# Turning six more blocks of a Chebyshev graph kernel with 32x32 squares and SBUF transfers

## The chip, the cores and the metric

One core of one Trainium2 chip. The metric is the device time of one execution in microseconds (us). Before the change the median of three runs is 973.4 us, from 973.2 to 974.09.

## What is computed

With x of 4096 x 128 and a sparse-valued but densely stored matrix adj of 4096 x 4096, all in 32-bit floats:

```
A' = alpha*adj + (1-alpha)*I ; deg = rowsum(A')
x1 = layernorm(x + relu((A' x / deg) W^T + b))
T0 = x1, T1 = adj T0, Tk = 2 adj T(k-1) - T(k-2)          k = 2..4
out = layernorm(x1 + sum_k c_k Tk theta_k)
```

The kernel evaluates the sum by a backward recurrence, so that it multiplies by adj five times: once in the graph layer and four times in the polynomial. These are the five sweeps, s = 0 to 4.

## The kernel before, in words

**Blocks, pieces, rows.** adj is cut into 8 x 8 blocks of 512 x 512, and a block into two pieces of 512 KB (128 partitions x 1024 floats x 2 halves of depth). A "row" g (0 to 39) is one block row of one sweep; sweep s has rows 8s to 8s+7, and every other sweep goes through them backwards. Loads of pieces go into the 8 slots of `raw`, all from SyncE's queue (SP, line 353), in one fixed order.

**Two products of one load.** In all sweeps but the last, a piece whose column block has its next vector ready is used twice: for this sweep (called "cur", product c) and for the sweep after it (called "next", product n, two pieces later, `LAG`). That needs the vector block that the row just before has made, already transposed and split. In the first sweep a row has its 16 pieces, and 2(g) of them are also used ahead.

**Split products.** A piece is split into a high part by ScalarE (`a_hi`, line 422) and a low part by VectorE (`a_lo`, line 553), four pieces ahead of their use (`AHEAD`) into 7 slots, and each product is six matmuls on TensorE (lines 806 to 808, in two halves). Some pieces of the first sweep are used directly (line 791, two slow matmuls). In the first sweep VectorE also adds most pieces into `col_sum` (line 539), which gives the degrees; some of these additions are done by accumulating transfers that GpSimd's queue issues.

**Closing a row.** When a row's products are done, VectorE joins them (`joined`). In the first sweep a chain follows: "deg" and "w" (matmuls on TensorE for the degrees and the dense layer, `layer0_rows` on VectorE, line 625), "dev" and "rstd", "norm" (ScalarE, line 435, writes x1 into `nat`), "turn" (x1's transpose, into `yt`, which held x in rows until then) and "first" (x1 times theta, line 873, which makes the vector block of the next sweep; its high part by ScalarE at line 502, its low part by VectorE at line 645). In the middle sweeps 1 to 3 the chain is "turn" alone, or "turn" and "land".

**The order written out.** `plan_order` (line 105) makes one list of products and stages, and TensorE, VectorE and ScalarE each walk through the same list, each waiting on semaphores only. A stage is put in at so many products after its row's last product (the numbers of `CLOSING`, line 163), first in, first out, and earlier where a product needs it. When a list entry "cur i" comes up, ScalarE and VectorE split piece i+4, and TensorE multiplies piece i.

**Two ways to transpose a 128 x 512 block.** On TensorE: four transposes into `p_turn` (`turn`, line 842), and ScalarE copies out. By squares: VectorE turns the 32x32 squares of the block with one instruction (line 753), and SP issues 16 SBUF-to-SBUF transfers of 16 KB, which put the squares in their places (`move_squares`, line 323). They count up the semaphore `landed`, and ScalarE then makes the high part (line 505). `by_queue(g)` (line 100) picks the rows for the second way: rows 2 to 6 of each middle sweep, 15 in all. SP takes up `move_squares(g)` when it comes to load number last(g) + 13 (line 340), that is ahead of all later loads, and waits there until VectorE has turned the squares.

```
i == steps[g]["last"] + RAW_SLOTS + AHEAD + 1        # L340, SP
stages = [(1, "turn"), (9, "land")]                   # L146, rows by queue
[(0, "deg"), (4, "w"), (6, "dev"), (7, "rstd"), (11, "norm"), (15, "turn"), (19, "first")]   # L164, first sweep
```

Of the kernel before, what the change touches and what calls it, by code (L numbers as in the profile page):

```python
# [12 lines left out]
P = 128  # L13
# [85 lines left out]

def by_queue(g):  # L100

    return NB <= g < (SWEEPS - 1) * NB and 2 <= g % NB <= NB - 2


def plan_order(pieces, steps):

    made_by = {(st["s"] + 1, st["n"]): st["g"] for st in steps}
    order, closing, lagging = [], [], []
    pos = 0

    def made(g):
        return ("first" if steps[g]["s"] == 0 else "land" if by_queue(g) else "turn", g)

    def close(key):
        while closing and made(key) in [it for _, it in closing]:
            order.append(closing.pop(0)[1])

    def emit(kind, h):
        nonlocal pos
        pc = pieces[h]
        j = pc["s"] + (kind == "next")
        if j >= 1:
            g = made_by[(j, pc["m"])]  # L130
            if kind == "cur" and made(g) in [it for _, it in closing]:
                while lagging:
                    emit("next", lagging.pop(0))
            close(g)
        while closing and closing[0][0] <= pos:
            order.append(closing.pop(0)[1])
        order.append((kind, h))
        pos += 1
        if kind == "cur" and h == steps[pc["g"]]["last"]:
            g = pc["g"]  # L140
            if pc["s"] == 0:
                stages = CLOSING_FIRST if g == 0 else CLOSING_LAST if g == NB - 1 else CLOSING[0]
            elif g == len(steps) - 1:
                stages = [(0, "tail")]
            elif by_queue(g):
                stages = [(1, "turn"), (9, "land")]  # L146
            else:
                stages = CLOSING[2 if pc["s"] == SWEEPS - 1 else 1]
            closing.extend((pos + d, (stage, g)) for d, stage in stages)

    for h, pc in enumerate(pieces):
        emit("cur", h)
        if pc["twice"]:
            lagging.append(h)
        while lagging and lagging[0] <= h - LAG:
            emit("next", lagging.pop(0))
    order += [it for _, it in closing]
    return order
# [8 lines left out]
]  # L167


CLOSING_FIRST = [(0, "deg"), (4, "w"), (6, "dev"), (7, "rstd"), (9, "norm"), (12, "turn"), (14, "first")]  # L170
CLOSING_LAST = [(0, "deg"), (1, "w"), (1, "dev"), (1, "rstd"), (1, "norm"), (4, "turn"), (5, "first")]


def graph_layers(nc, a_pieces, x_nat, x_t, alpha, w_t, b, theta, out):
# [32 lines left out]
    queue_at = {g: k for k, g in enumerate(queue_rows)}  # L207

    turned_due = {g: sum(1 for q in range(g + 1) if q not in queue_at) for g in range(len(steps))}
    tail = range(len(pieces) - TAIL, len(pieces))  # L210

    with ExitStack() as ctx:
# [75 lines left out]
            return slice(n * BLK + t * P, n * BLK + (t + 1) * P)  # L288


        squares, tiles = nat[:, 0, :], nat[:, 1, :]
        SQ = 32

        def t4(t):
            return slice(t * P, (t + 1) * P)
# [25 lines left out]
        @block.sync  # L321
        def _(sp):
            def move_squares(g):

                k = queue_at[g]
                sp.wait_ge(squares_turned, k + 1)
                if k == 0:
                    sp.wait_ge(turned, turned_due[NB])
                else:
                    sp.wait_ge(v_lo_ready, queue_rows[k - 1] + 1)  # L330
                for p in range(P // SQ):
                    for c in range(P // SQ):
                        sp.dma_start(
                            tiles[c * SQ:(c + 1) * SQ, :].rearrange("i (t f) -> i t f", t=MT)[:, :, p * SQ:(p + 1) * SQ],
                            squares[p * SQ:(p + 1) * SQ, :].rearrange("i (t n) -> i t n", t=MT)[:, :, c * SQ:(c + 1) * SQ],
                        ).then_inc(landed, 16)

            for i, pc in enumerate(pieces):
                for g in queue_rows:
                    if i == steps[g]["last"] + RAW_SLOTS + AHEAD + 1:  # L340
                        move_squares(g)
                if i >= RAW_SLOTS:
                    old = pieces[i - RAW_SLOTS]
                    if old["s"] == 0 and not old["queued"]:
                        sp.wait_ge(summed, in_sum[i - RAW_SLOTS])
                    if old["direct"]:
                        sp.wait_ge(direct_used, old["at"] + 1)
                    else:
                        sp.wait_ge(hi_ready, old["at"] + 1)
                        sp.wait_ge(lo_ready, old["at"] + 1)  # L350
                if pc["g"] == 0 and pc["part"] == 0:
                    sp.dma_start(yt[:, col(pc["m"])], x_nat[pc["m"]]).then_inc(x_in[pc["m"]], 16)
                sp.dma_start(raw[:, i % RAW_SLOTS, :], a_pieces[pc["n"], pc["m"], pc["part"]]).then_inc(raw_in[i % RAW_SLOTS], 16)
                if i == 4:
                    sp.dma_start(al[:, 0:1], alpha.to_broadcast([P, 1])).then_inc(al_in, 16)
                if i == 8:
                    sp.dma_start(wt[:], w_t).then_inc(w_in, 16)
                    sp.dma_start(bb[:], b.to_broadcast([P, P])).then_inc(b_in, 16)
                    sp.dma_start(th[:], theta).then_inc(th_in, 16)
                if pc["s"] == 0 and i == steps[pc["g"]]["first"] + 9:  # L360

                    sp.dma_start(vt[:, 0, col(pc["n"])], x_t[pc["n"]]).then_inc(xt_in[pc["n"]], 16)
            for q in range(2):
                t = TPH * q + 1
                sp.wait_ge(tile_dve, q + 1)
                sp.dma_start(out[steps[LAST]["n"], :, t, :], nat[:, ln_index(LAST) % 2, t4(t)]).then_inc(tile_stored, 16)
# [42 lines left out]
        def _(act):  # L409
# [54 lines left out]
            for kind, i in order:  # L464
# [26 lines left out]
                elif kind == "norm":  # L491
# [2 lines left out]
                    normalise(q, p_out[q % 2])  # L494
                    act.wait_ge(nat_ready, MT * (q + 1))
                    act.dma_start(out[n], nat[:, q % 2, :].rearrange("p (t f) -> p t f", t=MT)).then_inc(stored[q % 2], 16)
                elif kind == "turn" and s == 0:
                    act.wait_ge(turned, turned_due[g])
                    nc.scalar.copy(yt[:, col(n)], p_turn[:]).then_inc(vt_copied, 1)
                elif kind == "first":  # L500
                    act.wait_ge(first_done, g + 1)
                    nc.scalar.activation(v_hi[:, 1, col(n)], p_first[:], ACT.Copy).then_inc(v_hi_ready, 1)
                elif kind == "land":
                    act.wait_ge(landed, 16 * (P // SQ) ** 2 * (queue_at[g] + 1))
                    nc.scalar.activation(v_hi[:, (s + 1) % 2, col(n)], tiles, ACT.Copy).then_inc(v_hi_ready, 1)  # L505
                elif kind == "turn" and s < SWEEPS - 1 and g not in queue_at:
                    act.wait_ge(turned, turned_due[g])
                    nc.scalar.activation(v_hi[:, (s + 1) % 2, col(n)], p_turn[:], ACT.Copy).then_inc(v_hi_ready, 1)
# [5 lines left out]
        def _(dve):  # L514
# [97 lines left out]
            def layer0_rows(g):  # L612
# [6 lines left out]
                    dve.wait_ge(b_in, 16)  # L619
                if g >= 1:  # L620
                    dve.wait_ge(nat_ready, MT * g)
                if g >= 2:
                    dve.wait_ge(turned, g - 1)
                for t in range(MT):
                    ins = nc.vector.scalar_tensor_tensor(out=rows[:, t4(t)], in0=p_rows[:, t4(t)],
                                                         scalar=deg[:, 3, t:t + 1], in1=bb[:], op0=ALU.mult, op1=ALU.add)
# [75 lines left out]
            for kind, i in order:  # L702
# [41 lines left out]
                elif kind == "rstd":  # L744
                    inverse_deviation(ln_index(g))
                elif kind == "turn" and g in queue_at:
                    k, s, n = queue_at[g], steps[g]["s"], steps[g]["n"]
                    dve.wait_ge(joined, g + 1)
                    if k == 0:
                        dve.wait_ge(turned, turned_due[NB])  # L750
                    else:
                        dve.wait_ge(landed, 16 * (P // SQ) ** 2 * k)
                    nc.vector.transpose(squares, vt[:, s % 2, col(n)]).then_inc(squares_turned, 1)
                elif kind in ("first", "land") or kind == "turn" and g >= NB:
                    split_v_lo(g)

        @block.tensor
        def _(pe):
# [55 lines left out]
            def add_term(g):  # L814

                s, n = steps[g]["s"], steps[g]["n"]
                pe.wait_ge(vt_copied, n + 1)
                nc.tensor.matmul(cur_bank(g)[:], th[:, SWEEPS - 1 - s, :], yt[:, col(n)], start=True, stop=False)  # L818

            def project(g):  # L820
# [21 lines left out]
            def turn(g):  # L842

                s, n = steps[g]["s"], steps[g]["n"]
                if s == 0:
                    pe.wait_ge(nat_ready, MT * (g + 1))
                    if g >= 1:
                        pe.wait_ge(vt_copied, g)
                else:
                    pe.wait_ge(joined, g + 1)  # L850
                    if g == NB:
                        pe.wait_ge(vt_copied, NB)
                    elif g <= FINAL:
                        pe.wait_ge(v_lo_ready, g)
                    elif g == FINAL + 1:
# [9 lines left out]
            def first(g):  # L865
# [2 lines left out]
                    pe.wait_ge(theta_ready, 1)  # L868
                else:
                    pe.wait_ge(v_lo_ready, g)  # L870
                pe.wait_ge(vt_copied, g + 1)
                for t in range(MT):
                    ins = nc.tensor.matmul(p_first[:, t4(t)], yt[:, tile(n, t)], th[:, K - 1, :], start=True, stop=True)  # L873
                ins.then_inc(first_done, 1)
# [85 lines left out]
```

## Time and profile before

| | us |
|---|---|
| median of three runs | 973.4 |
| the profiled execution, its own time | 973.92 |
| its span, first to last instruction | 972.1 |
| TensorE busy | 956.1 (98%) |
| VectorE busy | 685.3 (70%) |
| ScalarE busy | 444.2 (46%) |

A matmul's row in the trace holds its pipelined duration, so overlapping ones add up to more than the time that passed; the chain of waits counts only the time by which each moved the end. Times in rows are from the span's start. In this text cN is the product of piece N for its own sweep and nN the one for the sweep ahead; the last pieces of rows 4, 5, 6, 9, 17 are 79, 95, 111, 135, 205.

### The profile page before, as it was taken

The numbers are of one execution on the slowest core, as the hardware profiler recorded it, in microseconds if no ns is written. First come the engines' busy times: TensorE is split into PE (matmuls) and PEld (weight loads), VectorE is DVE, ScalarE is ACT, GpSimd is POOL, SyncE is SP. The second block draws the span as 40 slices with busy tenths as digits, with TensorE's granted clock in tenths as the row PEclk, the third lists the DMA queues.
The fourth block names the chain that finished last, engine by engine and source line by source line (L and its number), as shares of the span: only waits on it lengthen the run. The fifth ranks groups of instructions, "written<-read, shape, count | busy, mean of one in ns | idle before, by whom it ended". The sixth has DMA issues, their size and how long they took to land.

```text
span 972.1 us, 12796 instructions
## 1 busy us (share of the span) xinstructions
PE 956.1 (98%) x4130; PEld 747.7 (77%) x4130; DVE 685.3 (70%) x831; ACT 444.2 (46%) x519; POOL 33.0 (3%) x32
## 2 busy tenths in 40 slices
PE   7999999999999999999999999999999999999997
PEld 3456777888887788888878888887788888877786
DVE  5999999899986565455466565555665555478986
ACT  1134445455455444444354444344444344357874
POOL 0111112010000000000000000000000000000000
PEclk9999999999999999999999999999999999999999
DMA  9998998987564656765765665765656764769992
GB/s 343 406 348 267 306 310 286 300 289 248 185 216 157 196 189 226 265 227 159 258 197 187 251 223 155 269 224 175 219 189 227 260 214 143 274 218 319 401 384 106
DMA packets 104127, 238.56 MB, mean 245 GB/s; under 512 B 42112, under 2 KB 46464, under 8 KB 104064
## 3 DMA queue, kind: packets, MB, share of 16 engines
q1 hardware_dynamic: 97632, 226.86, 66.8%
q0 software_dynamic: 2448, 8.91, 4.1%
q10 hardware_dynamic: 3984, 1.97, 0.7%
q8 instruction: 36, 0.59, 0.3%
q14 instruction: 27, 0.22, 0.1%
HBM read 231.67 MB, written 2.10 MB: 240 GB/s over the span
## 4 chain that ended last, share of the span: by engine, by line
PE 92%; DVE 4%; DMA 2%; ACT 1%; issue 1%; SPq 0%; DVEq 0%; ACTq 0%
PE p_cur L806 17%; PE p_cur L808 17%; PE p_cur L807 17%; PE p_next L806 10%; PE p_next L808 10%; PE p_next L807 10%; PE p_cur L791 5%; PE p_cur L818 3%; DMA raw<-a_pieces 2%; DVE col_sum L547 2%; PE p_turn L862 1%; PE p_first L873 1%; PE p_rows L828 1%; PE p_deg L839 1%; ACT a_hi L422 1%
## 5 line engine op out<-in xcount | busy, mean ns | idle before, releaser
L553 DVE TENSOR_TENSOR a_lo<-raw,a_hi 128x1024 fp32r<-128x1024 f32 x368 | 442.6, 1225 | 196.9 <-ACT a_hi L422 191.0
L422 ACT ACTIVATE a_hi<-raw 128x1024 fp32r<-128x1024 f32 x368 | 377.2, 1054 | 296.5 <-PE p_next L808 259.0
L806 PE MATMUL p_cur<-a_hi,v_hi 128*128 128x512 f32 x722 | 298.5, 413 | 0.7 <-issue 0.6
L808 PE MATMUL p_cur<-a_hi,v_lo 128*128 128x512 f32 x722 | 281.8, 390 | 0.0
L807 PE MATMUL p_cur<-a_lo,v_hi 128*128 128x512 f32 x722 | 281.3, 390 | 0.0
L806 PE MATMUL p_next<-a_hi,v_hi 128*128 128x512 f32 x448 | 179.1, 400 | 1.2 <-DVE v_lo L645 1.1
L808 PE MATMUL p_next<-a_hi,v_lo 128*128 128x512 f32 x448 | 174.6, 390 | 0.0
L807 PE MATMUL p_next<-a_lo,v_hi 128*128 128x512 f32 x448 | 174.5, 389 | 0.0
L806 PEld LDWEIGHTS p_cur<-a_hi,v_hi 128*128 128x128 f32 x722 | 135.6, 188 | 37.4 <-issue 11.2
L807 PEld LDWEIGHTS p_cur<-a_lo,v_hi 128*128 128x128 f32 x722 | 135.7, 188 | 35.3 <-issue 8.9
L808 PEld LDWEIGHTS p_cur<-a_hi,v_lo 128*128 128x128 f32 x722 | 135.5, 188 | 29.0
L539 DVE TENSOR_TENSOR col_sum<-col_sum,raw 128x1024 f32<-128x1024 f32 x79 | 99.9, 1264 | 0.9
L806 PEld LDWEIGHTS p_next<-a_hi,v_hi 128*128 128x128 f32 x448 | 84.1, 188 | 21.2 <-issue 4.4
L807 PEld LDWEIGHTS p_next<-a_lo,v_hi 128*128 128x128 f32 x448 | 84.2, 188 | 18.8 <-issue 1.9
L808 PEld LDWEIGHTS p_next<-a_hi,v_lo 128*128 128x128 f32 x448 | 84.1, 188 | 17.8
L791 PE MATMUL p_cur<-raw,yt 128*128 128x512 f32 x192 | 88.6, 604 | 6.1 <-DMA raw<-a_pieces 6.1
L791 PEld LDWEIGHTS p_cur<-raw,yt 128*128 128x128 f32 x192 | 36.1, 193 | 43.7 <-issue 32.9
L547 DVE TENSOR_TENSOR col_sum<-col_sum,raw 128x1024 f32<-128x1024 f32 x28 | 34.3, 1224 | 4.7 <-DMA raw<-a_pieces 2.6
L645 DVE TENSOR_TENSOR v_lo<-nat,v_hi 128x512 fp32r<-128x512 f32 x15 | 10.4, 693 | 37.4 <-ACT v_hi L505 37.4
L505 ACT ACTIVATE v_hi<-nat 128x512 fp32r<-128x512 f32 x15 | 9.5, 632 | 52.7 <-DMA nat<-nat 52.7
L818 PE MATMUL p_cur<-yt,th 128*128 128x512 f32 x62 | 31.9, 596 | 1.2 <-DVE vt L580 0.8
L442 ACT ACTIVATE vt<-p_next 128x512 f32<-128x512 f32 x14 | 8.4, 598 | 41.9 <-PE p_next L808 41.9
(107 smaller groups left out, 335.3 us busy)
## 6 DMA issues: line engine op xcount, KB each, us to landing
raw<-a_pieces SPq DMA_DIRECT2D x416, 512.0 KB, 5.3
col_sum<-a_pieces POOLq DMA_DIRECT2D x17, 512.0 KB, 7.3
nat<-nat SPq DMA_DIRECT2D x240, 16.0 KB, 1.9
yt<-x_nat SPq DMA_DIRECT2D x8, 256.0 KB, 9.8
vt<-x_t SPq DMA_DIRECT2D x8, 256.0 KB, 7.4
out<-nat ACTq DMA_DIRECT2D x7, 256.0 KB, 7.4
th<-theta SPq DMA_DIRECT2D x1, 320.0 KB, 10.8
out<-nat SPq DMA_DIRECT2D x2, 64.0 KB, 1.6
```

What stands on the lines that cost most here:

```text
L422: nc.scalar.activation(a_hi[:, slot(i), :], raw[:, i % RAW_SLOTS, :], ACT.Copy).then_inc(hi_ready, 1)
L539: nc.vector.tensor_tensor(acc, acc, raw[:, i % RAW_SLOTS, :], ALU.add).then_inc(summed, 1)
L547: nc.vector.tensor_tensor(acc, acc, raw[:, i % RAW_SLOTS, :], ALU.add).then_inc(summed, 1)
L553: nc.vector.tensor_tensor(a_lo[:, slot(i), :], raw[:, i % RAW_SLOTS, :], a_hi[:, slot(i), :].bitcast(F32), ALU.subtract).then_inc(lo_ready, 1)
L645: nc.vector.tensor_tensor(v_lo[:, (s + 1) % 2, col(n)], src, v_hi[:, (s + 1) % 2, col(n)].bitcast(F32), ALU.subtract).then_inc(v_lo_ready, 1)
L791: ins = nc.tensor.matmul(bank[:], yt[:, tile(m, pc["part"] * PT + t)], raw_tile(h, t), start=starts and t == 0, stop=ends and t == PT - 1)
L806: nc.tensor.matmul(bank[:], vh, hi, start=starts and t == 0, stop=False)
L807: nc.tensor.matmul(bank[:], vh, lo, start=False, stop=False)
L808: ins = nc.tensor.matmul(bank[:], vl, hi, start=False, stop=ends and t == PT - 1)
L818: nc.tensor.matmul(cur_bank(g)[:], th[:, SWEEPS - 1 - s, :], yt[:, col(n)], start=True, stop=False)
L828: ins = nc.tensor.matmul(p_rows[:, t4(t)], zt[:, t4(t)], wt[:], start=True, stop=True)
L839: ins = nc.tensor.matmul(p_deg[:, t:t + 1], half_sum[:, t4(t)], ones[:], start=True, stop=True)
```

## The change

Rows 4, 5 and 6 of the first sweep, and the second row of each middle sweep (rows 9, 17 and 25), are turned by squares and transfers too: 21 rows instead of 15. In the first sweep the squares are turned in the free half of `nat`, and the transfers write straight into `yt`, so ScalarE's copy (line 499) goes as well; TensorE waits for `landed` ahead of "first". There "turn" stands at 13 and "first" at 23 products after the row's last, in place of 15 and 19, and SP takes up the transfers at load last(g) + 21. Waits and counts follow.

```
-    return NB <= g < (SWEEPS - 1) * NB and 2 <= g % NB <= NB - 2
+    return g < (SWEEPS - 1) * NB and (1 if g >= NB else NB // 2) <= g % NB <= NB - 2
...
+                if by_queue(g):
+                    stages = CLOSING_QUEUED
...
+CLOSING_QUEUED = [(0, "deg"), (4, "w"), (6, "dev"), (7, "rstd"), (11, "norm"), (13, "turn"), (23, "first")]
...
+    copied_due = {g: sum(1 for q in range(g + 1) if q not in queue_at) for g in range(NB)}
...
-        squares, tiles = nat[:, 0, :], nat[:, 1, :]
+        tiles = nat[:, 1, :]
+        def squares(g):
+            return nat[:, (g + 1) % 2 if g < NB else 0, :]
+        def wait_moved(eng, g):
+            eng.wait_ge(landed, 16 * (P // SQ) ** 2 * (queue_at[g] + 1))
+        def wait_turned_x(eng, n):
+            if n in queue_at:
+                wait_moved(eng, n)
+            else:
+                eng.wait_ge(vt_copied, copied_due[n])
...
                 sp.wait_ge(squares_turned, k + 1)
-                if k == 0:
-                    sp.wait_ge(turned, turned_due[NB])
+                if g < NB:
+                    sp.wait_ge(pre_ready, g + 1)
+                elif queue_rows[k - 1] < NB:
+                    sp.wait_ge(turned, turned_due[NB - 1])
                 else:
                     sp.wait_ge(v_lo_ready, queue_rows[k - 1] + 1)
+                dst = yt[:, col(g)] if g < NB else tiles
...
-                            tiles[c * SQ:(c + 1) * SQ, :].rearrange("i (t f) -> i t f", t=MT)[:, :, p * SQ:(p + 1) * SQ],
-                            squares[p * SQ:(p + 1) * SQ, :].rearrange("i (t n) -> i t n", t=MT)[:, :, c * SQ:(c + 1) * SQ],
+                            dst[c * SQ:(c + 1) * SQ, :].rearrange("i (t f) -> i t f", t=MT)[:, :, p * SQ:(p + 1) * SQ],
+                            squares(g)[p * SQ:(p + 1) * SQ, :].rearrange("i (t n) -> i t n", t=MT)[:, :, c * SQ:(c + 1) * SQ],
...
-                    if i == steps[g]["last"] + RAW_SLOTS + AHEAD + 1:
+                    if i == steps[g]["last"] + RAW_SLOTS + AHEAD + (9 if g < NB else 1):
...
-                elif kind == "turn" and s == 0:
+                elif kind == "turn" and s == 0 and g not in queue_at:
                     act.wait_ge(turned, turned_due[g])
                     nc.scalar.copy(yt[:, col(n)], p_turn[:]).then_inc(vt_copied, 1)
...
-                if g >= 2:
-                    dve.wait_ge(turned, g - 1)
+                if g - 1 in queue_at:
+                    wait_moved(dve, g - 1)
+                elif g >= 2:
+                    dve.wait_ge(turned, turned_due[g - 2])
...
                 elif kind == "turn" and g in queue_at:
+                    if k > 0:
+                        wait_moved(dve, queue_rows[k - 1])
+                    if g < NB:
+                        dve.wait_ge(nat_ready, MT * (g + 1))
+                        if g - 1 not in queue_at:
+                            dve.wait_ge(turned, turned_due[g - 1])
+                        nc.vector.transpose(squares(g), nat[:, g % 2, :]).then_inc(squares_turned, 1)
                     else:
...
                         dve.wait_ge(joined, g + 1)
+                        nc.vector.transpose(squares(g), vt[:, s % 2, col(n)]).then_inc(squares_turned, 1)
...
             def first(g):
-                pe.wait_ge(vt_copied, g + 1)
+                wait_turned_x(pe, g)
```

## Rows read from the trace of the kernel before

**Rows 1.** The page: TensorE's busy time; VectorE and the DMA engines in 40 slices, tenths.

```profile
PE 956.1 (98%) x4130; PEld 747.7 (77%) x4130; DVE 685.3 (70%) x831; ACT 444.2 (46%) x519; POOL 33.0 (3%) x32
...
DVE  5999999899986565455466565555665555478986
...
PEclk9999999999999999999999999999999999999999
DMA  9998998987564656765765665765656764769992
```

**Rows 2.** The page: the chain that ended last, by engine.

```profile
PE 92%; DVE 4%; DMA 2%; ACT 1%; issue 1%; SPq 0%; DVEq 0%; ACTq 0%
```

**Rows 3.** Windows: busy time of PE, PEld, DVE, ACT, POOL, clock, DMA share, GB/s.

```profile
183.00:297.00 114.00, 114.00 (x534) 94.65 (x533) 106.19 (x134) 57.06 (x71) 8.95 (x6) 1.00 0.72 232
```

**Rows 4.** Groups by line: the transposes on TensorE.

```profile
L862 PE MATMUL p_turn<-ident,vt 128*128 128x128 f32 x48 | 7.2, 272 | 0.0
```

**Rows 5.** The chain from 183 to 300 us: start, duration, what.

```profile
197.14 0.44 PE p_turn L862 x4
...
203.04 0.89 PE p_first L873 x8
...
212.11 0.79 PE p_deg L839 x8
...
218.49 0.89 PE p_rows L828 x8
...
240.28 0.89 PE p_first L873 x8
...
259.80 0.89 PE p_rows L828 x8
...
281.59 0.89 PE p_first L873 x8
```

**Rows 6.** VectorE's timeline from 197 to 277 us: start, duration, what.

```profile
197.62 1.22 DVE L553 TENSOR_TENSOR a_lo<-raw,a_hi 128x1024 fp32r<-128x1024 f32 x1
...
220.63 1.12 DVE L625 SCALAR_TENSOR_TENSOR nat<-p_rows,deg,bb 128x128 f32<-128x128 f32 x4
...
231.96 1.22 DVE L553 TENSOR_TENSOR a_lo<-raw,a_hi 128x1024 fp32r<-128x1024 f32 x1
...
234.23 1.22 DVE L553 TENSOR_TENSOR a_lo<-raw,a_hi 128x1024 fp32r<-128x1024 f32 x1
...
260.91 1.12 DVE L625 SCALAR_TENSOR_TENSOR nat<-p_rows,deg,bb 128x128 f32<-128x128 f32 x4
...
274.47 1.22 DVE L553 TENSOR_TENSOR a_lo<-raw,a_hi 128x1024 fp32r<-128x1024 f32 x1
```

**Rows 7.** Timelines of VectorE, SP's queue and ScalarE: row 18 turned by squares.

```profile
515.85 0.71 DVE L753 STREAM_TRANSPOSE nat<-vt 128x512 f32<-128x512 f32 x1
...
516.59 10.65 SPq L333 DMA_DIRECT2D nat<-nat  x16
...
528.51 0.63 ACT L505 ACTIVATE v_hi<-nat 128x512 fp32r<-128x512 f32 x1 [3.64 <-DMA nat<-nat]
...
529.18 0.69 DVE L645 TENSOR_TENSOR v_lo<-nat,v_hi 128x512 fp32r<-128x512 f32 x1 [2.62 <-ACT v_hi L505]
```

**Rows 8.** The transfers of line 333, time from issue to landing, all 240.

```profile
DMA to landing us min/median/max: 1.8/1.9/4.7
```

**Rows 9.** Timelines of VectorE and TensorE around rows 9 and 17.

```profile
321.98 1.22 DVE L553 TENSOR_TENSOR a_lo<-raw,a_hi 128x1024 fp32r<-128x1024 f32 x1 [0.31 <-ACT a_hi L422]
...
334.18 0.39 PE L806 MATMUL p_next<-a_hi,v_hi 128*128 128x512 f32 x1
...
502.17 1.23 DVE L553 TENSOR_TENSOR a_lo<-raw,a_hi 128x1024 fp32r<-128x1024 f32 x1 [0.31 <-ACT a_hi L422]
...
517.56 0.39 PE L806 MATMUL p_next<-a_hi,v_hi 128*128 128x512 f32 x1
```

**Rows 10.** The loads of line 353 issued from 183 to 240 us, to landing.

```profile
DMA to landing us min/median/max: 3.2/4.9/8.3
```

**Rows 11.** Waits: who waited for whom; us in total, times, longest.

```profile
ACT a_hi L422 <- PE p_next L808: 259.0, 157, 2.6
```

More of the change, by code:

```diff
@@ L503, in _ @@
                 elif kind == "land":
-                    act.wait_ge(landed, 16 * (P // SQ) ** 2 * (queue_at[g] + 1))
+                    wait_moved(act, g)
                     nc.scalar.activation(v_hi[:, (s + 1) % 2, col(n)], tiles, ACT.Copy).then_inc(v_hi_ready, 1)
@@ L747, in _ @@
                     k, s, n = queue_at[g], steps[g]["s"], steps[g]["n"]
-                    dve.wait_ge(joined, g + 1)
-                    if k == 0:
-                        dve.wait_ge(turned, turned_due[NB])
-                    else:
-                        dve.wait_ge(landed, 16 * (P // SQ) ** 2 * k)
-                    nc.vector.transpose(squares, vt[:, s % 2, col(n)]).then_inc(squares_turned, 1)
+                    if k > 0:
[5 more added lines that the diff above has]
+                        nc.vector.transpose(squares(g), nat[:, g % 2, :]).then_inc(squares_turned, 1)
+                    else:
+                        if queue_rows[k - 1] < NB:
+                            dve.wait_ge(turned, turned_due[NB - 1])
+                        dve.wait_ge(joined, g + 1)
+                        nc.vector.transpose(squares(g), vt[:, s % 2, col(n)]).then_inc(squares_turned, 1)
                 elif kind in ("first", "land") or kind == "turn" and g >= NB:
@@ L816, in add_term @@
                 s, n = steps[g]["s"], steps[g]["n"]
-                pe.wait_ge(vt_copied, n + 1)
+                wait_turned_x(pe, n)
                 nc.tensor.matmul(cur_bank(g)[:], th[:, SWEEPS - 1 - s, :], yt[:, col(n)], start=True, stop=False)
@@ L847, in turn @@
                     if g >= 1:
-                        pe.wait_ge(vt_copied, g)
+                        pe.wait_ge(vt_copied, copied_due[g - 1])
                 else:
@@ L851, in turn @@
                     if g == NB:
-                        pe.wait_ge(vt_copied, NB)
+                        pe.wait_ge(vt_copied, copied_due[NB - 1])
                     elif g <= FINAL:
```

## The prediction

> **What bounds the kernel now.** I read the page first: TensorE is busy 98% of the span, and the granted clock reads 9 in every slice, so it is at its upper level throughout; VectorE reads 9 for most of the first third, and the DMA engines fall from 9 to between 5 and 8 after the first 250 us [rows 1]. The chain that ended last then says whose work sets the end: TensorE has 92% of it, VectorE 4% [rows 2]. Between 183 and 297 us, where three of the changed rows close, TensorE has no idle time, while VectorE is busy 106.19 of 114 us [rows 3]. So what leaves TensorE's queue is won, every wait put into it is lost, and VectorE has little room there. ScalarE waits for TensorE's "next" products because the split slots are full [rows 11]: splitting is paced by TensorE and can't make up for a pause of it.
>
> **What goes.** The change takes six groups of four transposes off TensorE. One such matmul reads 272 ns [rows 4], but they overlap: a group moves the chain by 0.44 us [rows 5]. I take 0.44, since the chain counts what the end feels: 6 x 0.44 = 2.6 us won. The Trainium skill, "TensorE: Matmul & The Clock Gate", section on PE-mode transpose, has about 275 ns for one 128x128 transpose in a kernel. The trace agrees for the single matmul (272 ns [rows 4]), but by that figure for each of 24 the gain would be an estimated 6.6 us, and the sum below 4 us lower. Three copies by ScalarE go too, worth nothing: ScalarE is the one that waits [rows 11].
>
> **What a turn by squares takes.** Row 18 shows it [rows 7]. VectorE's transpose takes 0.71 us and ends at 516.56; SP starts at once, its 16 issues take 10.65 us, and ScalarE gets the landed tile at 528.51, which is 11.95 after the transpose ended. Row 10, the first such row, has 11.67 from SP's start by the same reading. I use 11.8. From ScalarE's start to the end of VectorE's low part is another 1.36 us (529.18 + 0.69 - 528.51) [rows 7]. TensorE doesn't work on any of this, but it reaches a place in its list where it needs the result. For each of the six rows I compare the two times. A pair of half products, "a position" below, is six matmuls; from the end of "first" at 203.93 to "deg" at 212.11 there are six positions [rows 5], 1.363 us each.
>
> **First sweep, row 4.** TensorE needs `landed` at its "first", which moves from position 19 to 23, behind four more products (n89, c92, c93, c94), and it no longer has the turn: 203.04 + 4 x 1.363 - 0.44 = 208.05 [rows 5]. VectorE's turn stands behind c88, so behind the low part of piece 92 (four ahead), which ends at 197.62 + 1.22 = 198.84 [rows 6]. VectorE is thus some 5 us behind the place that TensorE has in the list at position 13 (about 194). It turns from 198.84 to 199.55; SP has by then issued load 99 (its slot came free with piece 91) and waits. Landed at 199.55 + 11.8 = 211.35: **TensorE waits 3.3 us**, and with the 0.44 the row costs 2.9.
>
> **Row 5.** "first" comes at 240.28 + 5.45 - 0.44 = 245.29 in old times [rows 5], and 2.9 later through row 4: 248.15. How much later is VectorE? Its `layer0_rows` needs the dense layer's matmuls, which ended at 218.49 + 0.89 = 219.38 [rows 5], and began at 220.63 [rows 6]; with TensorE 2.9 later they end at 222.2, so VectorE is 1.6 later. The turn stands behind the low part of piece 106, 231.96 + 1.22 = 233.18 [rows 6]; plus 1.6 and 0.71 gives 235.5. Here SP isn't there yet: load 115 is ahead of the transfers and needs piece 107 added and split, which takes 2.27 more (235.45 is the end of that split [rows 6]), and the issue 0.35. So SP starts at 238.1, and the tile is there at 249.9: **1.75 us** of waiting, and TensorE stands at 2.9 + 1.75 - 0.44 = 4.2 behind.
>
> **Row 6.** "first" at 281.59 + 5.45 - 0.44 = 286.6 [rows 5], plus 4.2: 290.8. The dense layer ended at 260.69 [rows 5] and VectorE took it up at 260.91 [rows 6], so VectorE is now 4.0 later. Turn behind piece 122: 274.47 + 1.22 + 4.0 = 279.7 [rows 6], end 280.4, then one piece and one load as in row 5 (2.6): 283.0, landed at 294.8. **4.0 us** of waiting. The first sweep then ends 4.2 + 4.0 - 0.44 = 7.8 us later. It is carried on in full, since nothing but TensorE's work lies between and the sweep's closing chain starts from its last product. VectorE's three turns (0.71 each) lie in the waits.
>
> **Second row of the second sweep (row 9).** The result is needed at n138. Before, row 9 turned on TensorE, and n138 began at 334.18 [rows 9]; without that turn it is 333.74. VectorE turns behind the split of piece 140, 321.98 + 1.22 = 323.2 [rows 9]: turned at 323.9, landed at 335.7, low part ready at 337.1. **3.4 us** of waiting, 2.9 net. What queues behind it: row 10's turn, transfers and landing start some 5 us later, since SP waits for `v_lo_ready` of row 9. They are needed at n146, 14 positions behind n138 (19 us), and take 14, so that is covered; ScalarE, which waits at "land" in front of its splits, has four pieces in hand.
>
> **Rows 17 and 25.** Here the rows' own order gives two more positions: n210 began at 517.56 [rows 9], now 517.12. Turn behind 502.17 + 1.23 = 503.4 [rows 9]: 504.1, landed 515.9, low part 517.3. A wait of about 0.15, so 0.3 us is won in each (row 25 has the same spacing), 0.6 together. If their cover is short by half a microsecond, they cost nothing and win nothing.
>
> **SP's queue.** Each set holds the loads behind it for some 10.6 us. In row 4, load 100 is issued at about 210 instead of 198.9, lands in 4.9 us at the median and 8.3 at most [rows 10], and VectorE adds piece 100 from about 217. That is covered at the median and 1 us late at the worst. In row 5 the held load is wanted some 11 us after its issue, in row 6 only in the next sweep. I take nothing for this.
>
> **Sum:** 7.8 + 2.9 - 0.6 = 10.1 us. The profiled execution had 973.92, so it goes to 984.0; it stands 0.5 above the median of 973.4, and I predict 983.5.
>
> **Bounds.** Downward: with every landing at the shortest seen (11.67 for a set) the four large waits shrink by little, but if VectorE reaches each turn one split (1.22 us [rows 6]) earlier than I read, they shrink by 4 x 1.3 with it, to about +5; that gives 978, and a little less if both hold. Upward: a last transfer that lands in 4.7 instead of 1.9 us [rows 8] costs 2.8 in each first-sweep row, 8.4 in all, 992. No stretch in these rows shows TensorE idle for 3 us in the middle of its work, so what its clock does after such a pause isn't priced; that too lies upward.
>
> **Rivals.** *All six are hidden, 970.8.* The place is TensorE's wait for `landed` ahead of "first" and for the low part ahead of n138; the point from which it decides is a landing at or before 208.05 and 333.74. For it speaks that 10 positions (13.6 us) lie between turn and first, more than the 12.5 of a set. Against it: VectorE's place, 5 us behind in row 4, and SP one piece behind in rows 5 and 6. It then wins the 2.6: 8 in 100. *The first sweep is hidden, the second is not.* If VectorE keeps nearer to TensorE in the first sweep than I read, its three rows win 1.3 and row 9 still costs 2.9: -1.3 + 2.9 - 0.6 = +1.0, 974.4, no change. Against it are the same rows: 5 in 100. *The transfers land late in the first sweep.* There they share the DMA engines with loads and with GpSimd's accumulating transfers, at a share of 0.72 [rows 3], where the 15 sets of before ran in quieter stretches. Up to +8.4 on top, 992, likely half: 987.5 and up, 10 in 100. The Trainium skill, "DMA: Bandwidth & Descriptors", section on queues, rings and completion order, says that a semaphore's increment lands only after all earlier writes of that DMA engine, across its queues. By that rule a set in the first sweep would wait for 512 KB transfers in flight, which is this rival; with 4.7 us at most over 240 transfers [rows 8] the trace so far shows it at most mildly. That the edit doesn't do what it says I exclude: the planner's rule gives the six rows as described, only "land" of row 9 is pulled ahead to n138.
>
> **Chances.** The forecast has 77 in 100. This kernel's measurement tells about 0.2% (1.9 us) from no change: faster means under 971.5, only the first rival; same is the second one and a little from two waits misread at once. Faster 0.08, same 0.05, slower 0.87. The range reaches from 976 (the downward bound with row 9 half hidden) to 990 (two thirds of the late landing) and leaves out both rivals below it and the worst of the third.
>
> **What would show it.** In the profile after: 24 fewer transposes in the groups; TensorE waiting for transfers at line 873 three times, about 3.3, 1.8 and 4.0 us, and at line 806 once, 3.4 us, with at most a few tenths at rows 17 and 25; SP's sets starting at about 199.6 in row 4, 0.05 after the squares, but 2.6 after them in rows 5 and 6; VectorE's busy time up by 4.3 us (six turns of 0.71). The forecast is wrong if those waits are missing (first rival), if the landing after SP's start is well over 11.8 (third), or if VectorE or ScalarE instead of a transfer is what TensorE waits for.

## The result: 20 us slower, twice the forecast

The changed kernel takes 993.94 us (median of 4 runs, 991.62 to 994.9) against 973.75 us before: a ratio of 1.020, 95% interval 1.0188 to 1.0212. I had forecast slower, by 10.1 us, within a range of 976 to 990. The direction held, and the place and length of each wait nearly did; the size did not.

The page of the changed kernel, its first two parts and the chain:

```profile
span 993.1 us, 12853 instructions
...
PE 963.0 (97%) x4106; PEld 751.4 (76%) x4106; DVE 689.4 (69%) x837; ACT 442.1 (45%) x516; POOL 32.9 (3%) x32
...
PEclk9999999989998999999999999999999999999999
...
PE 83%; DVE 6%; SPq 4%; issue 2%; DMA 2%; ACT 1%; DVEq 0%; ACTq 0%
```

24 transposes are gone from TensorE (4130 to 4106) and VectorE is busy 4.1 us longer (six turns by squares), both as forecast. TensorE's share of the chain falls from 92% [rows 2] to 83%, and SP's queue, which had none, has 4%: the 16 issues of a set now stand on the path. And PEclk isn't 9 in every slice any more, as it was [rows 1]. TensorE's waits, who waited for whom, us, times, longest:

```profile
PE p_first L903 <- DMA yt<-nat: 10.8, 3, 4.3
...
PE p_next L836 <- DVE v_lo L669: 4.1, 2, 3.0
```

The second row is 3.0 us at row 9, plus one of 1.1 us that the kernel before has as well. TensorE's timeline has them one by one (start, duration, what, idle before):

```profile
213.51 2.04 PE L903 MATMUL p_first<-th,yt 128*128 128x128 f32 x8 [4.34 <-DMA yt<-nat]
...
255.18 1.52 PE L903 MATMUL p_first<-th,yt 128*128 128x128 f32 x8 [2.44 <-DMA yt<-nat]
...
301.91 2.05 PE L903 MATMUL p_first<-th,yt 128*128 128x128 f32 x8 [4.00 <-DMA yt<-nat]
...
354.36 0.47 PE L836 MATMUL p_next<-a_hi,v_hi 128*128 128x512 f32 x1 [3.03 <-DVE v_lo L669]
```

Rows 4, 5, 6 and 9: 13.8 us in all, where I had 3.3, 1.75, 4.0 and 3.4, together 12.5. What I had not counted is in the duration of the first rows: eight small matmuls that took 1.05 us before now take 2.04. The windows around row 4 show why (us; busy time and count of PE, PEld, DVE, ACT, POOL; granted clock; DMA share; GB/s):

```profile
206.00:208.00 2.00, 2.00 (x10) 1.65 (x10) 2.00 (x3) 2.00 (x3) 1.65 (x1) 1.00 0.20 28
208.00:210.00 2.00, 1.17 (x6) 0.63 (x4) 2.00 (x2) 0.15 (x1) 1.16 (x2) 1.00 0.18 26
210.00:212.00 2.00, 0.00 (x0) 0.00 (x0) 2.00 (x3) 0.00 (x0) 0.00 (x0) 0.85 0.88 248
212.00:214.00 2.00, 0.49 (x2) 0.52 (x3) 2.00 (x2) 0.00 (x0) 0.83 (x1) 0.50 0.79 213
214.00:216.00 2.00, 2.00 (x10) 1.90 (x9) 0.18 (x1) 0.41 (x1) 0.03 (x1) 0.50 0.97 348
216.00:218.00 2.00, 2.00 (x6) 1.52 (x6) 1.77 (x2) 0.19 (x1) 0.00 (x0) 0.50 1.02 315
218.00:220.00 2.00, 2.00 (x13) 1.74 (x11) 0.74 (x2) 1.06 (x1) 0.00 (x0) 0.95 1.00 256
```

While TensorE stands still, its granted clock falls from 1.00 to 0.50, that is from 2.4 to 1.2 GHz, and it is still there for 4.7 us after work has begun again: 6 matmuls fall between 216 and 218, and 10 between 206 and 208. All four pauses have such a stretch behind them. In rows 4 and 6 the clock falls in the pause; in rows 5 and 9 it falls only 0.6 and 0.4 us after TensorE has started again. Row 5, whose pause ends at 255.18:

```profile
254.00:256.00 2.00, 0.82 (x6) 0.85 (x7) 0.21 (x1) 0.00 (x0) 0.00 (x0) 0.94 0.48 75
256.00:258.00 2.00, 2.00 (x8) 1.71 (x7) 0.63 (x1) 1.26 (x2) 0.00 (x0) 0.50 0.99 381
258.00:260.00 2.00, 2.00 (x7) 1.57 (x7) 1.69 (x3) 0.29 (x1) 0.00 (x0) 0.71 1.02 418
```

**The sum.** I take TensorE's lag behind the trace of before at the first matmuls that both kernels have in common after each row. It was 1.2 us before any changed row, grew by 6.3 at row 4, 3.9 at row 5, 6.1 at row 6 and 4.4 at row 9 (each with its saved turn taken off), and shrank by 0.4 to 0.5 at rows 17 and 25: 21.0, the difference of the two spans (993.1 and 972.1). Pauses 13.8, turns saved -2.6, start 1.2; **the 8.6 us that remain are the lower clock**: 2.4, 1.9, 2.5 and 1.9. The 1.2 us of the start are no effect of the change: in this execution the first load lands 0.24 later, and the first 36 matmuls, which no edit touches, take 18.01 us instead of 17.23. The profiled execution is also the longest of the four (994.9).

### The profile page after: what moved, and what is told of

The parts are those of the page before. It is cut to its first block, busy times and chain, and to the rows that moved or that the text cites. A ratio compares the mean times of both kernels' runs of the same rounds, so it can differ in the third digit from the quotient of the medians.

```text
span 993.1 us, 12853 instructions
## 1 busy us (share of the span) xinstructions
PE 963.0 (97%) x4106; PEld 751.4 (76%) x4106; DVE 689.4 (69%) x837; ACT 442.1 (45%) x516; POOL 32.9 (3%) x32
## 4 chain that ended last, share of the span: by engine, by line
PE 83%; DVE 6%; SPq 4%; issue 2%; DMA 2%; ACT 1%; DVEq 0%; ACTq 0%
PE p_cur L836 15%; PE p_cur L838 15%; PE p_cur L837 15%; PE p_next L836 9%; PE p_next L838 9%; PE p_next L837 9%; PE p_cur L821 5%; SPq L355 4%; PE p_cur L848 3%; DMA raw<-a_pieces 2%; DVE col_sum L561 2%; DVE col_sum L569 1%; DVE a_lo L575 1%; PE p_first L903 1%; ACT a_hi L444 1%
## 5 line engine op out<-in xcount | busy, mean ns | idle before, releaser
L836 PEld LDWEIGHTS p_cur<-a_hi,v_hi 128*128 128x128 f32 x722 | 136.6, 189 | 37.9 <-issue 11.2
L669 DVE TENSOR_TENSOR v_lo<-nat,v_hi 128x512 fp32r<-128x512 f32 x18 | 12.5, 692 | 47.0 <-ACT v_hi L527 47.0
```

The lines of the kernel that those rows point to most:

```text
L669: nc.vector.tensor_tensor(v_lo[:, (s + 1) % 2, col(n)], src, v_hi[:, (s + 1) % 2, col(n)].bitcast(F32), ALU.subtract).then_inc(v_lo_ready, 1)
L836: nc.tensor.matmul(bank[:], vh, hi, start=starts and t == 0, stop=False)
```

## The experiments

Two theories went into them. **P:** TensorE pauses for late transfers, and the clock falls in the pauses. **Q:** the sets disturb the first sweep as such: small transfers, SP's loads held behind them, VectorE's extra work. A third, R, says that the lower clock comes from something else than the pauses. The kernel before was timed again beside each group of runs; its medians there are 974.75 and 973.98, and each ratio is to the one beside it.

### Where the loss sits: two halves, and the sets without the waits

One line picks the rows (`by_queue`). The first has rows 9, 17 and 25 alone of the added ones:

```
+    return NB <= g < (SWEEPS - 1) * NB and 1 <= g % NB <= NB - 2
```

> Theory P (TensorE pauses for late transfers, and its granted clock falls in each pause): only row 9 pauses, 3.0 us, with 1.9 us of lower clock behind it, and three turns are saved (1.3 us): +3.5 us against before, so about 977. Theory Q (the sets disturb the first sweep by traffic, held loads and VectorE's turns, and the middle is harmless): about 0 to -1.3.

Measured: 977.36 us against 974.75, ratio 1.0036 (1.0023 to 1.0048), which is 2.6 us by the medians and 3.5 by the ratio. That is near P's number, but not by P's sum: the profiled execution pauses for 3.17 us at row 9 and keeps its clock (rows further down), so the 1.9 us of lower clock are not in it, and its start was 1.4 us late by chance. The second has rows 4, 5 and 6 alone:

```
+    return g < (SWEEPS - 1) * NB and (2 if g >= NB else NB // 2) <= g % NB <= NB - 2
```

> Both theories: the rest of the loss. P: pauses of about 4.3, 2.5 and 3.8 us, each with 1.7 to 2.7 us of lower clock, less 1.3: +16 us, 990. Q: all of the +20.

Measured: 990.39 against 974.75, ratio 1.0163 (1.0148 to 1.0179). By the ratios the halves are 3.5 and 15.9 us, 19.4 of the 20. The third keeps the kernel before, with TensorE's turns and places, and for rows 4 to 6 does the squares and transfers beside them, 16 from `nat` into a free part of `vt` (`move_extra`):

```
+                stages = stages[:5] + [(13, "extra")] + stages[5:]
+                    nc.vector.transpose(nat[:, (g + 1) % 2, :], nat[:, g % 2, :]).then_inc(squares_extra, 1)
+                    if i == steps[g]["last"] + RAW_SLOTS + AHEAD + 9:
+                        move_extra(g)
```

> The kernel before, with the squares and transfers of rows 4 to 6 done as well, into a place that nobody reads, while TensorE still turns these rows and waits for none of it. P: 0 to +1.5 us. Q: most of the +16, as the loads behind the sets, the traffic and VectorE's 2.1 us are all there.

Measured: 974.6 against 974.75, ratio 1.0001 (0.9992 to 1.001). TensorE's lag stays at 0.4 us from the first row to the last. Q falls: 48 small transfers, the loads held for 10 us three times and 2.1 us of VectorE's time are free as long as nobody waits for them. The whole loss is in the waiting.

### Is it the pause that brings the clock down?

The changed kernel, with matmuls of no use ahead of the four waits (the first call stands ahead of "first", the second ahead of n138):

```
+                for _ in range(count):
+                    nc.tensor.matmul(p_first[:], v_hi[:, q, :P], v_hi[:, q, :BLK], start=True, stop=True)
...
+                keep_busy({4: 18, 5: 10, 6: 16}.get(g, 0), 0)
...
+                        keep_busy(13, 1)
```

> The changed kernel; ahead of each of its four waits TensorE multiplies into a free bank (18, 10, 16 and 13 matmuls, nobody reads them), so that it works instead of pausing. P: the waits for transfers stay, but the granted clock stays at its upper level and its 8.7 us come back: about 985. Rival R (the lower clock has another cause, such as the transfers or the load of the chip): the clock falls all the same and the time is 994 or more.

Measured: 989.56 us, ratio 1.0158 (1.0143 to 1.0174) to before; 4.4 us less than the changed kernel. TensorE at row 4, and the windows there:

```profile
208.51 4.24 PE L900 MATMUL p_first<-v_hi 128*128 128x512 f32 x18
212.75 1.16 PE L911 MATMUL p_first<-th,yt 128*128 128x128 f32 x8
```

```profile
210.00:212.00 2.00, 2.00 (x11) 1.65 (x10) 2.00 (x3) 0.00 (x0) 0.00 (x0) 1.00 0.91 268
212.00:214.00 2.00, 2.00 (x14) 1.49 (x13) 1.68 (x2) 0.05 (x1) 0.86 (x1) 1.00 0.96 275
214.00:216.00 2.00, 2.00 (x10) 1.65 (x9) 1.42 (x2) 1.15 (x2) 0.00 (x0) 1.00 0.80 313
```

The transfers are the same and the clock reads 1.00 in the windows around all four rows, so R's transfers are not the cause. But only half of the 8.6 us came back, because the waits are longer. The filled ones measure 4.24, 2.26, 5.35 (3.79 filled, 1.57 empty) and 4.12 (3.12 filled, 1.00 empty), 16.0 instead of 13.8, and at rows 17 and 25 TensorE waits 0.8 us each. In rows 6 and 9 TensorE comes 5.1 and 6.3 us sooner than in the changed kernel, since it lost nothing to the clock before, and SP starts 5.0 and 6.1 us sooner too. What is longer is SP's issuing. Row 6's set in the changed kernel, then in this one:

```profile
290.29 10.25 SPq L355 DMA_DIRECT2D yt<-nat  x16
```

```profile
285.30 11.53 SPq L355 DMA_DIRECT2D yt<-nat  x16
```

In rows 6, 9, 17 and 25 a set takes SP 11.53, 11.18, 11.25 and 11.18 us here and 10.25 or 10.26 there, 4.1 us in all, which is nearly what didn't come back. The sets of the kernel before vary as well, from 10.26 to 11.36. Why one takes longer than another, and whether the filling has a part in it, stays open; the expected 985 took the waits to stay as they were.

Now a pause without any transfer, in the kernel before. First a short one, at row 4's "first", for VectorE's low part of piece 95:

```
+                if g == 4:
+                    pe.wait_ge(lo_ready, pieces[95]["at"] + 1)
```

> The kernel before, but at the first-sweep closing of row 4 TensorE waits for the low part of piece 95 ahead of its matmuls for the next sweep's vector, a pause of about 2.8 us without any transfer. P: +2.8 us and some 2 us more of lower clock, +4 to +5. R: +2.8 with the clock at its upper level.

Measured: 977.11 against 973.98, ratio 1.0038 (1.0023 to 1.0053); runs from 976.16 to 980.16. The profiled one paused for 2.76 us and kept its clock; its lag grew by 3.0. So this execution went as R had said, and P's 2 us of lower clock are missing:

```profile
206.81 1.13 PE L875 MATMUL p_first<-th,yt 128*128 128x128 f32 x8 [2.76 <-DVE a_lo L553]
```

```profile
206.00:208.00 2.00, 1.19 (x9) 1.19 (x10) 0.67 (x1) 0.02 (x1) 1.79 (x1) 1.00 0.78 242
```

Then a longer one, with "first" of row 4 at 23 and the wait for piece 98:

> The kernel before, without any further transfer; row 4's first-sweep vector product stands at 23 as in the changed kernel and waits for the low part of piece 98, a pause of about 3.9 us. Theory P (a longer pause alone brings the clock down, whatever causes it): +3.9 us and 2 to 2.5 us of lower clock, about +6.2. Rival R (the transfers bring it down): +3.9 at the upper level, as after the pause of 2.8 us in the shorter trial.

Measured: 979.93 against 974.75, ratio 1.0056 (1.004 to 1.0071). TensorE after the pause, and the window there:

```profile
213.00 2.05 PE L877 MATMUL p_first<-th,yt 128*128 128x128 f32 x8 [2.99 <-DVE a_lo L555]
```

```profile
214.00:216.00 2.00, 2.00 (x8) 1.81 (x8) 0.29 (x1) 0.60 (x1) 0.59 (x1) 0.50 0.78 271
```

The pause was shorter than I meant (2.99 us), and the clock fell all the same: the lag grew by 4.7, which is 3.0 and 1.7 behind it. No transfer set is near. A pause is enough. It isn't certain at this length, though. Four traces have a pause of about 3 us at the same place, row 9. With rows 9, 17 and 25 alone the clock held:

```profile
338.38 0.47 PE L836 MATMUL p_next<-a_hi,v_hi 128*128 128x512 f32 x1 [3.17 <-DVE v_lo L669]
```

```profile
338.00:340.00 2.00, 1.62 (x7) 1.41 (x8) 0.85 (x2) 0.00 (x0) 0.00 (x0) 1.00 1.01 358
```

In the changed kernel (3.03 us) it fell, and in the next experiment (3.03 us as well) it fell and stayed down for about 6 us:

```profile
344.00:346.00 2.00, 2.00 (x6) 1.55 (x5) 0.00 (x0) 0.00 (x0) 0.00 (x0) 0.50 1.03 418
346.00:348.00 2.00, 2.00 (x6) 1.58 (x5) 0.53 (x1) 1.06 (x1) 0.00 (x0) 0.50 1.02 364
348.00:350.00 2.00, 2.00 (x7) 1.57 (x7) 0.70 (x1) 0.00 (x0) 0.00 (x0) 0.69 0.26 38
```

In the fourth, the one with two queues below, it lasted 2.96 us and the clock held. So nearly the same pause cost 0, 1.9 and some 3 us on top of itself. What decides between them no run here shows.

### Bringing the sets forward

SP one load earlier in rows 5 and 6:

```
-                    if i == steps[g]["last"] + RAW_SLOTS + AHEAD + (9 if g < NB else 1):
+                    if i == steps[g]["last"] + RAW_SLOTS + AHEAD + (9 if g == 4 else 8 if g < NB else 1):
```

> The changed kernel; SP takes up the sets of rows 5 and 6 one load earlier, so that they start right behind the squares and not 2.6 us later. P: the pause of row 5 goes (2.5 us and 1.7 of clock), that of row 6 shrinks from 3.8 to about 1.5: -6 to -8 us against the changed kernel, 986 to 988. If the landing isn't what TensorE waits for: no change.

Measured: 984.81 us, ratio 1.0108 (1.0091 to 1.0125) to before, 9.1 less than the changed kernel, more than the 6 to 8 expected. Row 5 has no pause left and wins its 0.4; row 6 waits 1.25 us at the upper level and grows the lag by 1.0 instead of 6.1. So SP's arrival one load late, which the prediction had as 2.6 us, caused all of row 5's wait and most of row 6's; row 4, where SP was in time, keeps its 4.2 us.

Two queues for a set, SP and ScalarE with eight transfers each, in rows 4, 5, 6 and 9; the list of their closing has (15, "move") between (13, "turn") and (23, "first"):

```
+                elif kind == "move":
+                    act.wait_ge(squares_turned, queue_at[g] + 1)
...
```

> The changed kernel; in rows 4, 5, 6 and 9 ScalarE issues eight of the 16 transfers and SP the other eight, so that a set lands some 5 us sooner. P: no pause is left and the clock stays up: 970 to 974, as the prediction's first rival had it; unless ScalarE's splits come late behind its issues (3 us), which would show as TensorE waiting for the high parts. Q: still above 985.

Measured: 983.46 us, ratio 1.0097 (1.0081 to 1.0112). Not the 970 to 974 I hoped for, and the exception that I had named is why. SP's and ScalarE's queues at row 4:

```profile
200.35 5.59 SPq L355 DMA_DIRECT2D yt<-nat  x8
```

```profile
200.36 5.29 ACTq L534 DMA_DIRECT2D yt<-nat  x8
205.75 2.01 ACT L444 ACTIVATE a_hi<-raw 128x1024 fp32r<-128x1024 f32 x2 [7.96 <-PE p_next L851]
```

The set is issued in half the time, but ScalarE makes no high part for 8 us, VectorE waits for it, and then TensorE: for `a_hi` 3.3 us, for a landed tile 1.6, and for row 9's low part still 3.0. In row 9 both halves were issued by 335.9, but ScalarE, behind with its splits after issuing its half, took the tile up at 340.30 and VectorE at 342.60. The clock stayed at its upper level in all of these pauses, that of row 9 too:

```profile
343.44 0.47 PE L849 MATMUL p_next<-a_hi,v_hi 128*128 128x512 f32 x1 [2.96 <-DVE v_lo L682]
```

```profile
344.00:346.00 2.00, 2.00 (x10) 1.66 (x9) 0.00 (x0) 0.84 (x1) 0.00 (x0) 1.00 0.47 161
```

A wait had only changed its name.

### Only the rows that are not late

Rows 17 and 25 alone:

```
+    return NB <= g < (SWEEPS - 1) * NB and (1 if g >= 2 * NB else 2) <= g % NB <= NB - 2
```

> Only the second rows of the third and fourth sweep are turned by squares. P: no pause beyond 0.1 us, clock at its upper level throughout, -0.8 us against before (0.08%, at the edge of what can be measured). Rival: landing is late now and then and costs 0.5 us, no gain.

Measured: 974.03 against 974.75, ratio 0.9994 (0.9986 to 1.0003): not told apart from no change by the times. The trace has the two steps, lag 0.4 to 0.0 at row 17 and to -0.4 at row 25. Then rows 5 and 6 with it, their vector product as late as its user allows: the list has (25, "first") in row 5 and (26, "first") in row 6, where the change has (23, "first"):

```
+    return g in (5, 6) or NB <= g < (SWEEPS - 1) * NB and (1 if g >= 2 * NB else 2) <= g % NB <= NB - 2
+                    if i == steps[g]["last"] + RAW_SLOTS + AHEAD + (8 if g < NB else 1):
```

> Squares and transfers only where the result isn't late: rows 5, 6, 17 and 25. SP takes up the sets of rows 5 and 6 one load earlier than in the changed kernel, and the vector product stands at 25 and 26. P: no pause, four turns saved: -1.7 us against before. If a set lands over a microsecond later than forecast: one short pause, -0.5 to -1.

Measured: 972.99 against 974.75, ratio 0.9983 (0.9974 to 0.9992). TensorE's lag goes 1.1, 0.6, 0.2, -0.3, -0.7: 0.44 us for each of the four turns, and no new wait in the list. This beats both kernels. Last, rows 5 and 6 of it without 17 and 25:

```
+    return g in (5, 6) or NB <= g < (SWEEPS - 1) * NB and 2 <= g % NB <= NB - 2
```

> The same without rows 17 and 25: -0.9 us against before, half of the gain of the other.

Measured: 973.86, ratio 0.999 (0.9981 to 0.9999): half of it.

## Why the prediction was wrong in size and right in kind

**The step that failed** is one of the bounds: that no row shows what TensorE's clock does after a pause of 3 us, "isn't priced; that too lies upward". I left at nothing a cost that was 8.6 of the trace's 21 us (4.4 us came back when the pauses were filled), and let the range end at 990. My rows have no pause in the middle of TensorE's work [rows 1], but the trace of before has one at its start, which they leave out. Its first matmuls, and the same kind further on:

```profile
5.11 17.23 PE L791 MATMUL p_cur<-raw,yt 128*128 128x512 f32 x36 [5.11 <-DMA raw<-a_pieces]
...
51.09 7.03 PE L791 MATMUL p_cur<-raw,yt 128*128 128x512 f32 x16
```

```profile
L791 PE MATMUL p_cur<-raw,yt x192: 590/592/1222, 5.1 to 185.6; 128*128 128x512 f32 x192
```

The later 16 start 0.43 us apart (7.03 less the last one's 0.59, over 15). At that pace the first 36 would have taken 15.6 us; they took 17.23, and the very first 1.22 in place of 0.59. The clock column reads 1.00 there, so it doesn't name the cause, but the price was readable: an estimated 1.6 us behind a pause, 6.4 for four, and a forecast of about 990. A forecast of four pauses of 2 to 4 us in a kernel that otherwise has none had to carry a rival for it, with a chance of its own. The Trainium skill, "TensorE: Matmul & The Clock Gate", section "Why this matters for your kernels", advises against idle gaps between bursts of matmuls, since one can put the clock back to half. By that rule the forecast would have had more than the waits themselves. The traces agree for most pauses (0.50 at those of 4.34, 2.44, 4.00 and 3.03 us in the changed kernel, and nothing of it where the waits were filled), but pauses of 3.17, 2.96 and 2.76 us kept 1.00.

**The waits** were a smaller part of the miss: 13.8 us where I had 12.5. That they came so near is partly luck. In rows 6, 9, 17 and 25 SP took about 10.25 us for a set, near the shortest of any kernel here; where it took 11.2 to 11.5, in the kernel with filled waits, the six rows waited 17.6 us in all, where I had 12.8. That kernel took 989.56 with its clock up, so the clock alone doesn't make the difference to 983.5. The 1.2 us of the start belong to no term.

**What held, step by step.** The turns are worth 0.44 us each on the chain, not the 272 ns times four of the rows: rows 17 and 25, and all four rows of the best kernel, show 0.4 to 0.5. The places were right: TensorE was at row 4's "first" at 209.17 (208.05 plus the 1.2 of the start), the squares ended at 200.61, SP followed at 200.65 in row 4 and 2.75 us after the squares in rows 5 and 6 (I had 0.05 and 2.6). I charged nothing for held loads and the work beside them, and the kernel with extra sets shows nothing. Rows 17 and 25 waited for nothing. Their cover is as thin as the sum said: with 1 us more of issue time they waited 0.8 each.

**What was off by a little.** From SP's start to TensorE's start I took 11.8 us everywhere. It was 12.9 in row 4, 12.3 in row 5, 11.6 in row 6. In row 4 the last transfer was issued at 210.44, the chain has 2.94 us behind it, and GpSimd had issued a 512 KB transfer at 208.86: the third rival, at 1 us instead of 8.4. Every other kernel with this set issued from SP alone has it too (3.3 to 3.6 us for the slowest transfer of row 4, where the median is 1.9); with two queues the set was out before GpSimd issued at 211.80, and its slowest took 2.5. The Trainium skill, "DMA: Bandwidth & Descriptors", section on queues, rings and completion order, has the rule that such a completion waits for earlier writes of its DMA engine from all queues; these rows agree, but no run here tried it alone. Row 5 waited 2.44 instead of 1.75, row 9 3.0 instead of 3.4.

**The first rival**, that all six are hidden, failed for the reason given: VectorE reaches its turn 5 us after TensorE passes that place, and SP one load later still. Where I removed the second cause and gave rows 5 and 6 two or three positions more, it came true for these two.

## What to carry to other kernels

Moving work off the busiest engine wins only what its chain shows (0.44 us here), and a result that comes back late costs the wait and possibly the clock behind it. So compare, for each use, the time at which the consumer gets there with the time at which the producer's own queue gets there, in that trace; one place in a list is many microseconds apart on different engines. Take the rows with a margin, leave the others, and treat a pause of several microseconds of TensorE as a cost of up to twice its length.

## What the runs showed of the hardware

- The granted clock fell to 0.50 in or within 0.8 us after ten pauses of TensorE, the shortest of 2.26 us (row 5 with rows 4 to 6 alone) and 2.44 us, the others 2.99 to 4.34. It held at 1.00 through pauses of 3.17, 2.96, 2.76 and 2.60 us, and through every one of 1.62 us or less. So length alone doesn't decide at 2.3 to 3.2 us; what else does stays open.
- Behind a pause the lower level lasted between 3 and 6 us of work and cost 1.7 to about 3 us.
- An SBUF-to-SBUF set of 16 transfers of 16 KB takes SP 10.24 to 11.78 us to issue, 0.64 each from start to start at the shortest. Issued from two queues at once, eight took 5.1 to 6.3 us on each, which is half a set's time or little more.
